# A transformer block with routed experts on one core: turning each chunk's output inside the next chunk

**Profile.** How to read it: one execution, slowest core, us unless ns; L and a number is a source line. 1 busy time by engine, 2 the same in 40 slices (tenths; PEclk the granted TensorE clock), 3 DMA queues, 4 the chain that set the end, 5 groups by cost and what they waited for, 6 DMA issues and landing times.

```text
span 874.4 us, 15179 instructions
## 1 busy us (share of the span) xinstructions
PE 790.2 (90%) x5440; PEld 466.0 (53%) x5440; DVE 667.8 (76%) x1020; ACT 553.2 (63%) x1063; POOL 373.9 (43%) x378
## 2 busy tenths in 40 slices
PE   5987799999999999999999987479999999999997
PEld 4553344444444444444444325467787787877875
DVE  5899588888888888888888805767777767677775
ACT  3940677777777777777777785555555555555553
POOL 5780131213312122121231345546676766766764
PEclk9995699999999999999999999669999999999998
DMA  6495510111101111011110000052222132131200
GB/s 221 153 316 186 183 38 4 40 40 41 39 3 40 40 40 40 3 40 40 40 39 3 3 2 1 0 97 68 62 70 72 48 84 71 61 72 63 69 25 12
DMA packets 33113, 53.98 MB, mean 62 GB/s; under 512 B 4768, under 2 KB 14496, under 8 KB 32544
## 3 DMA queue, kind: packets, MB, share of 16 engines
q1 hardware_dynamic: 31312, 50.48, 20.6%
q10 hardware_dynamic: 1744, 2.73, 0.9%
HBM read 37.34 MB, written 15.34 MB: 60 GB/s over the span
## 4 chain that ended last, share of the span: by engine, by line
PE 45%; POOL 21%; issue 13%; ACT 9%; DVE 9%; DMA 1%; POOLq 0%; DVEq 0%; ACTq 0%; SPq 0%
POOL gw_f L507 19%; PE ps L1033 15%; PE ps L1055 15%; PE ps L997 8%; ACT probs L595 6%; DVE neg L775 5%; PE ps L1003 2%; DMA x_sb<-in_x 1%; PE ps L960 1%; PE ps L1018 1%; PE ps L961 1%; ACT k L561 1%; ACT xn L630 1%; ACT g_hi L671 1%; PE ps L954 1%
## 5 line engine op out<-in xcount | busy, mean ns | idle before, releaser
L775 DVE TENSOR_REDUCE neg<-ps 128x2 f32<-128x1024 f32 (+3 forms) x320 | 344.8, 1115 | 57.8 <-PE ps L997 36.6
L595 ACT ACTIVATE probs<-ps 128x512 f32<-128x512 f32 (+2 forms) x640 | 320.5, 555 | 106.1 <-PE ps L1055 98.3
L441 POOL TENSOR_SCALAR_AFFINE_SELECT probs<-probs 128x512 f32<-128x512 f32 x128 | 81.2, 635 | 357.4 <-ACT probs L595 357.4
L507 POOL TENSOR_TENSOR gw_f<-g_f,wb 128x512 f32<-128x512 f32 x128 | 187.1, 1476 | 98.7 <-DVE g_f L887 98.6
L1055 PE MATMUL ps<-q,k 64*128 64x512 f32 (+3 forms) x768 | 154.7, 426 | 19.0 <-ACT probs L595 13.4
L1033 PE MATMUL ps<-probs,v_unit 128*32 128x512 f32 (+3 forms) x1536 | 165.8, 504 | 0.3 <-POOL probs L441 0.2
L892 DVE TENSOR_TENSOR g_lo<-gw_f,g_hi 128x512 fp32r<-128x512 f32 x128 | 115.6, 904 | 53.8 <-ACT g_hi L671 53.6
L1055 PEld LDWEIGHTS ps<-q,k 64*128 64x128 f32 x768 | 69.8, 188 | 146.7 <-ACT probs L595 132.6
L997 PE MATMUL ps<-k,q 64*128 64x512 f32 (+2 forms) x640 | 127.6, 429 | 7.6 <-DVE neg L775 7.3
L671 ACT ACTIVATE g_hi<-gw_f 128x512 fp32r<-128x512 f32 x128 | 80.7, 632 | 73.8 <-POOL gw_f L507 66.9
L667 ACT ACTIVATE s_f<-ps 128x512 f32<-128x512 f32 x128 | 75.8, 592 | 58.4 <-PE ps L1157 58.4
(11 more groups left out here) (115 smaller groups left out, 719.3 us busy)
## 6 DMA issues: line engine op xcount, KB each, us to landing
wb<-expert_w SPq DMA_DIRECT2D x64, 256.0 KB, 3.3
q<-q_split SPq DMA_DIRECT2D x64, 104.0 KB
k<-k_split SPq DMA_DIRECT2D x64, 96.0 KB
q_split<-qk_hi SPq DMA_DIRECT2D x16, 256.0 KB, 3.9
k_split<-qk_hi SPq DMA_DIRECT2D x16, 256.0 KB, 3.9
x_sb<-in_x SPq DMA_DIRECT2D x4, 512.0 KB, 4.5
q_split<-qk_lo SPq DMA_DIRECT2D x8, 256.0 KB, 3.9
k_split<-qk_lo SPq DMA_DIRECT2D x8, 256.0 KB, 4.0
```

The costliest lines, as they stand in the source:

```text
L507: nc.gpsimd.tensor_tensor(gw_f[:, f % AHEAD, :], g_f[:, f % AHEAD, :], wb[:, f // 2, :], ALU.mult).then_inc(S["gw_done"], 1)
L595: nc.scalar.activation(probs[:, q % BUFS, heads[0]:heads[-1] + 1, off:], ps[:, at % SCORE_RING, 0:len(heads) * (CH - off)].rearrange("p (h ...
L775: nc.vector.tensor_reduce(dst, src, axis=X, op=ALU.max, negate=True).then_inc(S["emptied"], 1)
```

**Starting point.**

- time, median of 3: 876.54 us (876.48 to 878.57)
- profiled execution, its own time: 876.46 us
- its span: 874.4 us
- PE busy: 790.2 us, 90%
- VectorE (DVE) busy: 667.8 us, 76%
- ScalarE (ACT) busy: 553.2 us, 63%
- GpSimd (POOL) busy: 373.9 us, 43%

**Task.**

```python
h = _layernorm(x, axis=-1) * (1 + cb) + sb
# feed-forward net on h, H = 128, I = 256, E = 8:
h1 = jnp.einsum('th,eih->tei', x, w1)
h3 = jnp.einsum('th,eih->tei', x, w3)
y = jnp.einsum('tei,ehi->teh', jax.nn.silu(h1) * h3, w2)
out = jnp.einsum('te,teh->th', expert_w, y)
# and back in the block:
x = x + gb * _L0_ffn_ref(h, ...)
```

**Change tried.** The output of chunk i is turned by TensorE after the third down-projection of chunk i + 1 (`OUT_TURN = 2`), and added by VectorE before its fourth step; gb_now is set there too. The copy to y_sb stays where it was. SyncE stores chunk i - 1 between the loads of weights for experts 3 and 4 of chunk i + 1. The first chunk comes out of the loops, and the last chunk's output is finished behind them.

```diff
+        OUT_TURN = 2
@@ SyncE
-            with sp.Fori(0, NCH - 1) as i:
+            def next_wb(i, first=False):
                 for e in range(E):
                     sp.wait_ge(S["gw_done"], NF * i + (2 * e + 2))
                     load_wb(i + 1, e)
-                store(i)
+                    if e == E // 2 - 1 and not first:
+                        store(i - 1)
+
+            next_wb(0, first=True)
+            with sp.Fori(1, NCH - 1) as i:
+                next_wb(i)
+            store(NCH - 2)
             store(NCH - 1)
@@ VectorE
-            def chunk(i, last=False):
-                nc.vector.tensor_copy(gb_now[:], gb_chunk[:].rearrange("p b k -> p (b k)")[:, ds(i, 1)]
-                                      ).then_inc(S["gb_cur"], 1)
+            def finish_out(i):
+                dve.wait_ge(S["y_tp"], i + 1)
+                dve.wait_ge(out_written, 16 * i + START)
+                nc.vector.tensor_tensor(o_sb[:], ps[:, 5, :].rearrange("p (a d) -> p a d", a=CB),
+                                        x_sb[:, ds(CB * i, CB), :], ALU.add).then_inc(S["o_ready"], 1)
+
+            def chunk(i, first=False, last=False):
                 for f in range(NF):
+                    if f == OUT_TURN + 1:
+                        if not first:
+                            finish_out(i - 1)
+                        nc.vector.tensor_copy(gb_now[:], gb_chunk[:].rearrange("p b k -> p (b k)")[:, ds(i, 1)]
+                                              ).then_inc(S["gb_cur"], 1)
                     if f + SPLIT_AHEAD < NF:
                         keep_lo(i, f + SPLIT_AHEAD)
...
-                dve.wait_ge(S["y_tp"], i + 1)
-                dve.wait_ge(out_written, 16 * i + START)
-                nc.vector.tensor_tensor(o_sb[:], ps[:, 5, :].rearrange("p (a d) -> p a d", a=CB),
-                                        x_sb[:, ds(CB * i, CB), :], ALU.add).then_inc(S["o_ready"], 1)
...
-            with dve.Fori(0, NCH - 1) as i:
+            chunk(0, first=True)
+            with dve.Fori(1, NCH - 1) as i:
                 chunk(i)
             chunk(NCH - 1, last=True)
+            finish_out(NCH - 1)
@@ TensorE
-            def chunk(i, last_chunk=False):
-                for f in range(NF):
-                    down(i, f)
-                    if f + AHEAD < NF:
-                        up(i, f + AHEAD)
-                    elif not last_chunk:
-                        up(i + 1, f + AHEAD - NF)
+            def turn_out(i):
                 pe.wait_ge(S["y_evac"], i + 1 + START)
                 pe.wait_ge(S["o_ready"], i + START)
                 for a in range(CB):
                     last = tp(ps[:, 5, a * P:(a + 1) * P], y_sb[:, a * P:(a + 1) * P], identf[:])
                 last.then_inc(S["y_tp"], 1)
+
+            def chunk(i, first_chunk=False, last_chunk=False):
+                for f in range(NF):
+                    down(i, f)
+                    if f == OUT_TURN and not first_chunk:
+                        turn_out(i - 1)
+                    if f + AHEAD < NF:
+                        up(i, f + AHEAD)
+                    elif not last_chunk:
+                        up(i + 1, f + AHEAD - NF)
...
-            with pe.Fori(0, NCH - 1) as i:
+            chunk(0, first_chunk=True)
+            with pe.Fori(1, NCH - 1) as i:
                 chunk(i)
             chunk(NCH - 1, last_chunk=True)
+            turn_out(NCH - 1)
```

**Predicted.** The prediction took the wait for y_sb on VectorE to bound each chunk boundary; 2.27 us leaving against 1.68 + 0.59 returning sums to zero over 7 boundaries. It forecast 876.0 us, range 870.0 to 881.5.

**After the run.** The kernel now needs 1.5% more time.

| | before | changed |
|---|---|---|
| time, median of 4 | 877.56 us (876.48 to 878.99) | 891.10 us (888.70 to 893.32) |
| profiled execution, its own time / span | 876.46 / 874.4 us | 890.47 / 888.5 us |
| one chunk, from y_sb to y_sb | 35.07 us | 37.48 us |

The ratio is 1.0153, with a 95% interval of 1.012 to 1.0186: slower by 13.5 us. The chunk times are mean distances between starts of y_sb in the traces: (837.40 - 662.04) / 5 before, (849.47 - 662.09) / 5 after. Attention is not touched, and the first y_sb even starts 0.7 us earlier (626.22 for 626.95); the loss is in the chunks behind it.

The account below looks back on a forecast made before the run.

Parts of the forecast that it names:

- The transposes: no gain from moving them: Chunk boundary on TensorE: 2.27 us leave it, 1.68 of waiting and 0.59 of transposes return; zero over 7 boundaries.
- The small gain that the prediction allowed for: TensorE's restart at the boundary, 0.33 us for 0.23, possibly falling inside the wait: 7 x 0.1 = 0.7 us.
- Which should swallow them: VectorE's 46.4 us of waits before 47 g_lo should absorb the moved addition (0.69 us) and gb_now.
- slower way: No VectorE idle time at every second step; fourth-step gates pushed back, TensorE waits for banks: 4.8 us, 881.3 us.
- So the 1.68 us stay: TensorE's boundary wait for y_sb keeps its 1.68 us, now before the next chunk's down-projection, since VectorE's order is unchanged.
- The alternative by which a new rhythm moves y_sb by 0.8 us: VectorE reaches y_sb 0.8 us sooner at the chunk ends; 7 boundaries give 5.6 us: 870.9 us.
- What bounds the boundary: TensorE waits at chunk ends for y_sb, which VectorE reaches late behind a g_f and a g_lo; 1.4 us average.

**Why the prediction was wrong.**

The main cause: the change puts VectorE's addition to the output (0.68 us, with a copy of 0.14) into a step at which VectorE had no idle time. That shifted the alternating rhythm of VectorE's waits by one step, so that the copy of the accumulator, y_sb, came 0.8 us later at six of the seven boundaries between chunks, all but the first; TensorE then stood 2.6 instead of 1.7 us, and its clock fell to half for about 3.4 us each time. The kernel went from 877.56 to 891.10 us. With the addition and that copy one step later, and nothing else altered, it took 875.37 us beside 875.27 for the kernel before.

- **The transposes: no gain from moving them. Right.** The prediction said that the next chunk's down-projection waits for the same y_sb as the transposes did, so the wait stays, and the transposes cost in the stream what they cost at the boundary. With the rhythm restored the kernel measured the same as before (ratio 1.001, 0.9995 to 1.0025), a chunk 34.99 us for 35.07. Putting the transposes back at the chunk's end, with the addition left in the next chunk, did not help either (893.04 us). Inside the stream they cost some 0.44 us, a little less than the 0.59 that the prediction moved there: 0.35 until the next matmul starts (706.93 to 707.28), and the one behind it starts 0.09 us later than usual. The small gain that the prediction allowed for, the first matmul's slow start hidden in the wait, did not come: at the one boundary of the changed kernel that kept its clock the next matmul still started 0.33 us behind the first (627.10 to 627.43).

- **"Which should swallow them": the step that failed.** The prediction took VectorE's 46.4 us of waits before 47 g_lo as slack that could take the addition anywhere. The waits are not spread: from step 4 of a chunk on, every second g_lo waits 0.4 to 1.25 us and the others not at all. The prediction itself said so in its slower way, and yet summed with the average. The addition was put before step 5's g_lo, which had no wait. It pushed that g_lo and the g_f behind it back, and after it step 7 waited in place of step 6. This happened anew in every chunk behind the first, with step 4 waiting each time as before the change. The total of the waits before g_lo hardly changed (46.4 us before, 46.7 after, 47 times each), only which steps have them; a sum over the stage could not show it.

- **"So the 1.68 us stay": wrong with it.** The prediction kept TensorE's idle stretch at a boundary as it was, because the change leaves alone the order of VectorE's instructions in front of y_sb. The order did stay, but the g_lo in front of y_sb, which had found its g_hi ready, now had to wait for it: y_sb started 1.92 us after the start of TensorE's last matmul instead of 1.11. The alternative by which a new rhythm moves y_sb by 0.8 us was named, with the right size and on the faster side only. Rows for both signs were there: at a chunk's end the g_lo just ahead of y_sb had no wait, the one before it 1.25 us. A flip puts the wait directly in front of y_sb, and y_sb came later, not sooner.

- **The slower way that was named was not the one that happened.** It did start from the right step: VectorE has no idle time before every second g_lo. But it had TensorE waiting for its banks inside the chunk, at 4.8 us in all. No such wait appears among the changed kernel's; after 640 us TensorE's waits are for y_sb (six of 2.4 us, and 0.92 for the last) and, near the end, for g_lo (three, 2.7 us in all, where it was one of 2.0).

- **The clock had no term.** The prediction priced an idle stretch by its length alone. The clock is the larger part: with eight useless matmuls in TensorE's wait the kernel took 882.30 us and a chunk 35.90, so 1.58 of the 2.41 us lost in a chunk are the clock and 0.83 the late y_sb. Between the starts of one y_sb and the next the changed kernel lost 0.8 us the first time (the later y_sb alone, as the clock had not yet fallen), 5 x 2.4 in the next five and 2.4 up to the last: 15.2 us. The first y_sb came 0.7 us earlier and the end behind the last is 0.4 shorter, which leaves the 14.1 us between the spans.

- **What bounds the boundary was read rightly.** The prediction put the wait down to the copy's place in VectorE's queue, behind a g_f and a g_lo. With the copy to y_sb ahead of that g_lo, and the rest as changed, the wait is gone at all boundaries but the first, the clock holds, and the kernel takes 866.61 us, 1.0% under the kernel before (0.9872 to 0.9922). The order on VectorE was the lever, not the place of the transposes. The kernel before with this copy moved was not run, so what is gained by it alone is not shown.

What stays open: why a late g_lo of an odd step keeps the odd steps waiting from then on, and why the next chunk's step 4 waits again all the same, was not taken apart. The traces show both.

**What to carry to other kernels.**

When a row says "waits of 1 us, 47 times" on an engine with twice as many instructions, list the instructions one by one before putting new work among them: here 0.7 us of work was free before a step that waited (875.37 beside 875.27 us), and one step earlier it shifted the waits of the rest of the chunk. Where a critical copy hangs behind such a queue, look first at its place in that queue. And price an idle stretch of TensorE with what follows it: if the stretch grows, look in the trace for slow matmuls behind it. Here they cost 1.6 us for a stretch 0.9 us longer.

**What the runs showed of the hardware.**

In the changed kernel the granted clock fell to 0.50 at all six boundaries with an idle stretch of 2.5 to 2.6 us (2.4 us by the wait), and not at the first, with 1.8 us (1.66 by the wait). With the transposes back at the boundary it fell behind the long stretch too (0.50 from 664.4 us on, behind a wait of 2.43), and without them it did not fall behind short ones (waits of 1.5 to 1.6 us with the addition one step later). The moment of the fall varied: at the last boundary of the changed kernel the window from 850 to 851 us read 0.85, with work back at 850.26, and at the last boundary of the run with the transposes put back the window from 851 to 852 us read 0.84, all of it idle, with work back only at 852.18. So the clock can fall while TensorE still stands. In the changed kernel an idle stretch 0.9 us longer cost 1.6 us more in slow matmuls. With eight useless matmuls in the wait, and 0.7 us of it left idle, the clock did not fall.

The g_lo and gw_f stretch one another. The shortest g_lo take 0.68 us and the shortest gw_f 1.29. The g_lo that starts at 698.54, while a gw_f runs until 699.07, takes 1.08 us: it ends 0.55 us after the gw_f does. The gw_f that starts at 700.96, under a g_lo that runs until 701.48, takes 1.65. The Trainium skill, SBUF — State Buffer, says that a VectorE instruction with two inputs in SBUF contends with a GpSimd instruction that reads SBUF (Who interferes with whom), and that the one that comes second is held up until the first ends (Summary: rules for kernel authors). In these two cases the second was the longer one, which agrees; the sizes fall short of a full hold-up, and the measurement decides. The g_lo ended 0.13 us sooner than a whole one of 0.68 begun at 699.07 would, and the gw_f was 0.36 us longer for an overlap of 0.52. That the overlap is the cause is not shown by a run of its own. It may be a part of the coupling that ties the two engines into a rhythm; no run here isolates that either.
